# Step 3 of an attention round: key transposes first, a quarter of the second query projection and its squares last; in step 4 ScalarE evacuates before it rounds

## The diff under test

In step 3 of a round slot 3 (transposes of the new keys) goes ahead of the remainder of slot 2: TensorE does three quarters of the second query projection in step 2 and the last quarter in step 3, behind the key transposes. The squares (ScalarE) and the rotation products (VectorE) of that projection stay in step 3 but move from ahead of the evacuations to behind slot 3 on ScalarE, and behind the new keys' low half on VectorE. In step 4 ScalarE evacuates the transposed probabilities before it rounds the next ones. The start of the attention follows the same order.

```diff
@@ ScalarE
-                    if j in (1, 2, 3) and not last:
+                    if j in (1, 2) and not last:
                         slot(n, j - 1, n + 1)
                     if not (first and j == 0):
                         o_evac(n if j > 0 else n - 1, m - 1, (j - 1) % J)
+                    if j == 4:
+                        pt_evac(m, j)
                     if not (last and j == J - 1):
                         prob_hi(m + 1, j + 1)
-                    pt_evac(m, j)
+                    if j != 4:
+                        pt_evac(m, j)
                     if not (last and j >= J - 3):
                         kt_evac(m + 3, j + 3)
                     if j in (3, 4, 5) and not last:
                         slot(n, j, n + 1)
+                    if j == 3 and not last:
+                        slot(n, j - 1, n + 1)
...
-                for j in range(4):
+                for j in (0, 1, 3, 2):
                     slot(None, j, 0)
@@ VectorE
-                    if j in (1, 2, 3) and not last:
+                    if j in (1, 2) and not last:
                         slot(n, j - 1, n + 1)
                     if j in (3, 4, 5) and not last:
                         slot(n, j, n + 1)
+                    if j == 3 and not last:
+                        slot(n, j - 1, n + 1)
...
-                for j in range(7):
+                for j in (0, 1, 3, 2, 4, 5, 6):
                     slot(None, j, 0)
@@ TensorE
-                def project(nn, bank, w, cols, g):
-                    for c in range(KC):
+                def project(nn, bank, w, cols, g, chunks=range(KC)):
+                    for c in chunks:
...
                     if j == 2:
                         pe.wait_ge(s["rope"], nn * 3 + 1)
                         pe.wait_ge(s["vh_lo"], nn + 1)
-                        project(nn, PB[0], wq, WQ, g).then_inc(s["q_mm"], 1)
+                        project(nn, PB[0], wq, WQ, g, range(KC - 1))
                     if j == 3:
...
                         last.then_inc(s["kn_mm"], 1)
+                        project(nn, PB[0], wq, WQ, g, (KC - 1,)).then_inc(s["q_mm"], 1)
```

## The program it belongs to

```python
bsz, seqlen, _ = x.shape            # x seen as (4, 128, 512) here; 64 sequences of 32 in the run
q = jnp.einsum('bsd,ed->bse', x, Wq).reshape(bsz, seqlen, HQ, D)     # HQ = 32, D = 128
k = jnp.einsum('bsd,ed->bse', x, Wk).reshape(bsz, seqlen, HK, D)     # HK = 8
v = jnp.einsum('bsd,ed->bse', x, Wv).reshape(bsz, seqlen, HK, D)
q = _rmsnorm(q, q_norm_w)
k = _rmsnorm(k, k_norm_w)
q = _rope(q, pos)
k = _rope(k, pos)
L = NPP * PSIZE                                                      # 512 cached keys
kc = k_cache[block_table].reshape(bsz, L, HK, D)
vc = v_cache[block_table].reshape(bsz, L, HK, D)
k_all = jnp.concatenate([kc, k], axis=1)
v_all = jnp.concatenate([vc, v], axis=1)
...
scores = jnp.einsum('bqhd,bkhd->bhqk', q, k_all) * SCALE
scores = jnp.where(valid[:, None, None, :], scores, -1e+30)
probs = jax.nn.softmax(scores, axis=-1)
o = jnp.einsum('bhqk,bkhd->bqhd', probs, v_all)
return jnp.einsum('bse,de->bsd', o.reshape(bsz, seqlen, HQ * D), Wo)
```

## The kernel as it stood

| | before |
|---|---|
| median of 3 runs | 2869.04 us |
| profiled execution: its own time, its span | 2875.16 us, 2873.4 us |
| TensorE matmuls busy | 2681.7 us (93%) |
| ScalarE busy | 2075.7 us (72%) |
| VectorE busy | 2034.3 us (71%) |
| GpSimd busy | 1246.1 us (43%) |
| from 1000 to 2000 us of the span: TensorE, ScalarE, VectorE, GpSimd busy | 984.45, 786.69, 725.92, 500.67 us |
| granted TensorE clock in the same stretch | 1.00 |

### Profiler output for the unedited kernel

The page is one execution under the profiler, slowest core; times in us unless marked ns, Lnnn a source line. Parts: engine busy times, 40 slices in busy tenths (PEclk is TensorE's granted clock), DMA queues, the critical chain, the costliest instruction groups (busy, mean ns, idle before and its releaser), DMA issues. The chain is left out here.

```text
span 2873.4 us, 85665 instructions
## 1 busy us (share of the span) xinstructions
PE 2681.7 (93%) x27372; PEld 1812.2 (63%) x27372; DVE 2034.3 (71%) x5492; ACT 2075.7 (72%) x5558; POOL 1246.1 (43%) x1731
## 2 busy tenths in 40 slices
PE   1888889699999999999999999999999999999999
PEld 1444454466666666666666666666666666666664
DVE  5767667577777777777777777777777777777774
ACT  4545545577777777777777777777777777777773
POOL 3030110554444445544444444455555555555532
PEclk8999999899999999999999999999999999999999
DMA  6656656433333343433333444333334433333333
GB/s 205 197 187 211 197 162 210 164 122 122 125 127 122 120 164 122 148 122 124 128 122 109 170 137 138 120 120 120 120 121 164 150 123 127 126 121 121 120 127 121
DMA packets 112276, 406.63 MB, mean 142 GB/s; under 512 B 18099, under 2 KB 42995, under 8 KB 78579
## 3 DMA queue, kind: packets, MB, share of 16 engines
q0 software_dynamic: 38288, 273.17, 28.0%
q1 hardware_dynamic: 73954, 133.05, 13.9%
HBM read 350.07 MB, written 47.71 MB: 138 GB/s over the span
## 5 line engine op out<-in xcount | busy, mean ns | idle before, releaser
L1279 DVE SCALAR_TENSOR_TENSOR PH<-SS,st,PH 128x544 f16<-128x544 f32 x512 | 464.1, 906 | 1.3 <-ACT PH L1193 1.3
L1193 ACT ACTIVATE PH<-SS,st 128x544 f16<-128x544 f32 x512 | 382.7, 747 | 69.9 <-DVE st L1275 61.9
L111 PE MATMUL bank<-PT,KV 128*128 128x128 f16 x2048 | 371.2, 220 | 38.8 <-ACT PT L1200 38.8
L1266 DVE COPY SS<-SN 128x32 f32<-128x32 f32 x512 | 124.6, 243 | 386.1 <-PE bank L113 365.3
L1151 ACT ACTIVATE SS<-SS,st 128x544 f32<-128x544 f32 x512 | 388.4, 759 | 0.0
L1267 DVE CUSTOM_DVE_ANT_0 SS<-bank,MK,mnew 128x512 f32<-128x512 f32 x512 | 381.1, 744 | 0.0
L1451 PEld LDWEIGHTS bank<-ident,PH 128*128 128x128 f16 x4096 | 293.2, 98 | 124.7 <-issue 12.3
L113 PE MATMUL bank<-PT,KV 128*128 128x128 f16 x2048 | 370.5, 219 | 0.0
L112 PE MATMUL bank<-PT,KV 128*128 128x128 f16 x2048 | 370.4, 219 | 0.0
L1199 ACT ACTIVATE PT<-bank 128x512 f32<-128x512 f32 x512 | 303.2, 592 | 71.8 <-PE bank L1452 71.6
L1053 POOL DMA_INDIRECT KV<-kv_split,ic x256 | 298.7, 1167 | 107.7 <-issue 77.3
(11 more groups left out here) (275 smaller groups left out, 7570.0 us busy)
## 6 DMA issues: line engine op xcount, KB each, us to landing
wqkv<-in_bulk SPq DMA_DIRECT2D x72, 512.0 KB, 4.2
w_split<-wqkv SPq DMA_DIRECT2D x80, 256.0 KB
kv_split<-wqkv SPq DMA_DIRECT2D x128, 128.0 KB
wqkv<-w_split SPq DMA_DIRECT2D x24, 512.0 KB, 4.5
WO<-w_split SPq DMA_DIRECT2D x16, 512.0 KB, 5.7
VN<-VH SPq DMA_DIRECT2D x256, 32.0 KB, 1.8
YT<-in_x SPq DMA_DIRECT2D x4, 1024.0 KB, 7.6
KV<-kv_split,ic POOLq DMA_INDIRECT x256, 5.9
```

Of the source, the lines that this page charges most:

```text
L111: pe.matmul(psum, left(0), right(0), start=first, stop=False, skip_group_check=True)
L1193: act.activation(PH[:, j % 2, 0, :], SS[:, j % 2, :], ACT.Copy, scale=st[:, j % 2, 4:5]).then_inc(s["ph_hi"], 1)
L1279: dve.scalar_tensor_tensor(PH[:, j % 2, 1, :], SS[:, j % 2, :], st[:, j % 2, 4:5], PH[:, j % 2, 0, :], ALU.mult, ALU.subtract).then_inc(s[ ...
```

## Expected

TensorE was taken to bound the attention rounds. A lost copy would add up to 0.44 us a round, 28 us in 63 rounds; a won copy leaves about 2868 us. Forecast 2886 us, between 2852 and 2902 us.

## Timing with the edit

New time over old: 1.0077, so slower.

The kernel is slower: 2891.12 us, the median of 4 runs (2889.0 to 2893.36), beside 2868.94 us for the kernel before (now 4 runs too), a ratio of 1.0077 (95% interval 1.0063 to 1.009). The profiled execution has a span of 2891.3 us. The granted TensorE clock is 0.983 over the span and TensorE's matmuls are busy for 2681.7 us, as before, so what was added is waiting.

The account below looks back on a forecast made before the run.

Parts of the forecast that it names:

- The wait of 0.48 us: TensorE's weighing in step 4 waits for ScalarE's evacuation of step 3; filling it would save 30 us over 63 rounds.
- the gain would not arrive: Step 5, second query half: TensorE half a microsecond earlier only waits for GpSimd's last product, as GpSimd's chain starts no earlier.
- the rotation products would end later: VectorE's products feeding GpSimd's second sum move from an end at 1560.27 to 1561.5, behind three evacuations and four squares.
- the copy would lose against the sum: VectorE's copy at about 1561.8 meets GpSimd's 1.28 us sum; losing delays TensorE's step 5 transposes about a microsecond.
- two cases: Copy against GpSimd's sum: if it loses, 28 us more in 63 rounds; if it wins, near 2868 us.
- up to 0.44 us a round: Estimated lengthening of each round if VectorE's copy loses against GpSimd's sum, 28 us in 63 rounds.
- If the copy wins: Case where VectorE's copy is not held up by GpSimd's sum: GpSimd's chain keeps the round unchanged, near 2868 us.

## Afterwards

### Why the prediction was right

The main cause of the loss is a clash that now falls on TensorE's path. VectorE's rotation products of the second query half come later, and behind them comes a chain (a copy of 32 columns, the masked scores, the rounding of the probabilities' low half) for which TensorE waits in step 5. The change brings that copy to 0.12 us behind the start of GpSimd's second sum, the one for the second half of the new queries, of 1.26 us. The copy takes 1.19 us in place of 0.18 and ends with the sum, and TensorE waits 0.76 us a round for the end of the chain. With that copy written as a reduction at the same place, and nothing else altered, the time went from a ratio of 1.0077 to 0.9976 (2864.2 us).

The kernel before had a clash of the same size in that chain. There the sum met the rounding at the chain's end (1.88 us in place of 0.77), so that from the start of the copy to the end of the rounding VectorE took 2.84 us before (1561.86 + 1.88 - 1560.90) and takes 2.75 us after (1570.60 + 0.77 - 1568.62). But before, the chain ended at 1563.74, 0.88 us ahead of TensorE's transposes. Two rows of the kernel before, GpSimd's first sum and these transposes:

```profile
1555.78 1.26 POOL L1072 TENSOR_TENSOR TQ<-TQ,T 128x512 f32<-128x512 f32 x1 [0.48 <-DVE T L1307]
...
1564.62 0.39 PE L1451 MATMUL bank<-ident,PH 128*128 128x128 f16 x4
```

Counted from the start of GpSimd's first sum, the chain ends 7.96 us later before (1563.74 - 1555.78) and 8.85 us later after (1571.37 - 1562.52), and the spare time is used up. So lateness and clash make the kernel slower only together: the kernel before has the clash without the lateness, the kernel with the reduction the lateness without the clash, and both are faster than the changed one.

- The wait of 0.48 us that the change was said to remove, TensorE's weighing in step 4, is removed: 27.5 us of it between 700 and 2700 us, and none after. What it is worth was put at 30 us. With GpSimd's second sum shrunk to one column, which takes both the clash and GpSimd's delay away, TensorE had no regular wait left and the kernel took 2844.8 us, 27.6 us under the kernel before beside it. That size was about right.
- That the gain would not arrive because GpSimd's last product has no slack and its sum would not start earlier is right for the kernels without the clash: by the reduction, or with the copy a step earlier, TensorE waited about 0.35 us a round for that product (21.7 and 21.9 us in 57 rounds), and only 0.2 to 0.3% was left of the 0.9% that the shrunk sum gave. The sum does start as late as before, 5.98 us after the first one (1568.50 - 1562.52), where it was 6.09 us (1561.87 - 1555.78). In the changed kernel itself the product is not what holds TensorE: it ends at 1572.27, 0.99 us before TensorE transposes it.
- That the rotation products would end later, at 1561.5 in place of 1560.27, is right in size: counted from the start of GpSimd's first sum they ended 4.49 us later before (1560.27 - 1555.78) and 5.81 us later after (1568.33 - 1562.52), a shift of 1.3 us where 1.2 was estimated. This lateness alone does not make the kernel slower than before: the two kernels just named have it too. But it is not free: in both of them GpSimd idles 0.58 us until the third product lets its sum start.
- That the copy would lose against the sum was held open between two cases. It lost, as the order of starts shows: the sum starts 0.58 us after the start of the third product, the copy 0.70 us after it. The forecast of 2886 us, set between the two cases, stands beside 2891.1.
- The size was put at up to 0.44 us a round; the rounds read from the traces are 0.35 us longer, which in 63 rounds is the measured difference. The new wait, 0.76 us on average, replaces the old one of 0.48. The agreement is in part luck: the prediction gives no working for the 0.44, and it does not count that the rounding, which took 1.88 us before, is free of the clash when the copy has it. By the rows the copy starts 0.98 us later (6.10 against 5.12 us from the first sum), takes 1.01 us longer, and the rounding 1.11 us less.
- "If the copy wins, GpSimd's chain holds the round where it is, near 2868 us" does not hold in general: the price depends on how the copy wins. With the reduction, which takes the clash away, the kernel took 2864.2 us. When GpSimd was made to wait for the copy, the kernel took 2886.2 us: its sum began 0.4 us later after the products, and the rounding and the next GpSimd operation then stood behind each other (1.15 and 0.66 us).
- ScalarE's new order in step 4, evacuation ahead of rounding, is not the cause: put back alone, the kernel took 2890.2 us, with a wait of 0.71 us at the weighing instead.

The Trainium skill, "SBUF — State Buffer", section "Who interferes with whom", says that VectorE and GpSimd share a pair of ports and that "Whoever issues first gets the shared pair for the whole instruction; the other **fully blocks** (not throttle)"; by it copies can need the pair, and a `tensor_reduce` on this chip never contends. The traces here agree on both: 1.19 us for the copy, which ends 0.05 us after the sum, and 0.19 us for the reduction inside the sum. Beside one other GpSimd instruction, a power, no block showed (the last section).

### What to carry to other kernels

A removed wait pays only as far as the next engine in line lets it: look at the neighbour that ended last at the following hand-over (here GpSimd's product, done 0.13 us before TensorE's weight load for it, 1565.06 + 1.06 against 1566.25) before counting the gain. When a reordering moves an instruction of VectorE, look which GpSimd instruction it now stands beside: 0.12 us behind the start of a sum, a copy took a microsecond longer. An instruction that is longer at one place than the others of its kind (here a rounding of 1.88 us beside others of 0.77 in the kernel before) can mark a clash that costs nothing yet; look how much time is to spare behind it before moving what feeds it. Where such a clash can't be moved into idle time, another form of the same operation, like a reduction over one element in place of a copy, can take it away without touching the order.

### What the runs showed of the hardware that was not expected

Not all GpSimd work holds VectorE up. In the changed kernel VectorE's rounding, both of whose big inputs lie in SBUF, the memory on the chip that both engines use, ran for 0.77 us, its usual time, from 1570.60 on, while GpSimd raised 128x4 values to a power from 1570.02 to 1571.06, whereas the same rounding took 1.88 us beside GpSimd's sum in the kernel before. What sets the two apart was not tried. Nor do the recorded starts always tell which of the two will be held up: in that kernel the rounding's record starts at 1561.86, 0.01 us ahead of the sum's, and the rounding is the one that took longer.

The blocking works in both directions. The small GpSimd operation behind the sum takes 0.19 us in the changed kernel. In the kernel with the reduction it started 0.17 us after VectorE's rounding, took 0.67 us and ended 0.06 us after it (1559.02 against 1558.96), and GpSimd's last product ended 0.46 us later after the sum's start than in the changed kernel (4.23 against 3.77 us). Without the 0.48 us it would by the same rows have ended at an estimated 1560.84 (1561.32 - 0.48), ahead of 1561.11, where TensorE's wait of 0.35 us for it began (1561.46 - 0.35), so this second clash is probably what kept the reduction's gain at 0.24%. That was not tried.
